# Sequence 0's norm, base and unit parts of the second attention, moved into the end of the first feed-forward

## Chip, core and metric

The kernel runs on one core of a Trainium2 chip, in one launch. Its engines work side by side, each through its own instructions in order, and wait for each other on semaphores: TensorE (PE in the rows, its weight loads PEld), VectorE (DVE), ScalarE (ACT), GpSimd (POOL) and SyncE, whose queue SP issues the DMA transfers. The metric is the device time of a whole execution in microseconds (us); lower is better.

## The reference

A transformer stretch on 16 sequences of 512 rows by 256, in float32, four layers with a residual each:

```python
x = x + attn_a(layernorm(x))   # 16 heads, strided and fixed masks
x = x + ffn(layernorm(x))      # 256 -> 704 -> 256, FP4 rounding in blocks of 16 on x, hidden and weights
x = x + attn_b(layernorm(x))   # 8 heads, cosine term beside the dot product
x = x + ffn(layernorm(x))
```

Of the second attention this matters: `qq` and `kq` are projections of the normed rows to 8 numbers for each head, and `fid = (qq . kq) / (|qq| |kq|)` is the cosine that goes through `fid * (1 + 0.1 sin(pi fid))` and is added to the scaled scores ahead of the softmax. So a sequence's rows must be normed, projected and scaled to unit length before its first cosine product.

## The kernel before

Four stages follow one another: `attention_a`, `prepare` with `ffn` ("f1"), `attention_b`, and `ffn` again ("f2"). Each is one block; all engines meet at a block's end, and SP comes to it only when its last store has landed. The rows of all sequences stay on chip in `xs` during f1, and f1 writes them to memory, from which `attention_b` reads them.

**The feed-forward.** `ffn` works on 4 tiles of 128 rows for each sequence s = 0..15; below, tile 14.1 is tile 1 of sequence 14. Each engine's `body(s)` runs through slots n. In slot n of sequence s PE does, in this order: `expand` to the gate (L1304) of tile s.n; `turn_hidden` (L1313) of the tile three back; `expand` to the up part (L1304) of tile s.n; `down` (L1321) of the tile three back; and `front_turn` (L1289), which turns the input of the tile two ahead into the PSUM bank `xT_bank`. That bank is a single one. ScalarE copies it out (`front_move`, L1237, the first thing of its next slot), then VectorE takes the difference (`front_low`, L1169, the first thing of its slot). In this text that pair is the tile's takeover; `s_xTm` counts it, and a tile's gate waits for its own takeover. After it VectorE does in a slot `hidden` (L1179 to L1191, which needs gate and up), `residual` (L1208) of the tile three back, the input's norm, scales or rounding for a sequence ahead, and `round_hidden` (L1199, L1202) of the tile before. ScalarE does after `front_move` the silu (L1245), `move_hidden` (L1260) of the tile three back, the input's magnitude (L1010) and `magnitude` (L1253) of the tile before. GpSimd divides and scales by the FP4 block scales (L1136 `f_hu`, L1144 `f_hq`, L955 `f_xu`, L961 `f_xq`). The last sequence has three further slots, 15.4 to 15.6, in which only the tiles behind are finished.

**The second attention.** `attention_b` runs `body(s)` for s = -2 to 16; in 16 slots of 4 steps each it works on sequence s and, at slots set by the list `B_JOBS`, prepares s + 1 and s + 2. For sequence 0 the bodies s = -2 and s = -1 have nothing else to cover this. One after the other come: loading the rows (L1542), statistics (L1685 to L1693), the power -0.5 on GpSimd (L1606), standardising on ScalarE (L1889), turning (jobs xT0 and xT1, L1977), the projection to the cosine's base (B0, L1984), its squares, their sums by head (N0, L1988), the power -0.5 of 64 sums a row on GpSimd (L1612), spreading it (L1776), turning it (G0, L1992), the product with the base (L1748), its half-precision high part (L1860) and low part (L1616), and eight transfers that place both parts in `units` (L1561), which GpSimd has zeroed before (L1675). Then `dots` (L2037) makes the first cosine products in slot 8 of body -1. ScalarE's sine (L1910) and VectorE's product (L1784) follow; PE does the Q, K and V projections in between.

Of the kernel before, what the change touches and what calls it, by code (L numbers as in the profile page):

```python
# [11 lines left out]
P = 128  # L12
# [625 lines left out]
def prepare(nc, ident, wguT, wdT, a, w, front):  # L638
# [5 lines left out]
    with ctx:  # L644
# [11 lines left out]
        u = sb("u", [P, 2, F])  # L656
        mag = sb("mag", [P, F])
# [355 lines left out]
def ffn(nc, tag, front, ident, wguT, wdT, x_from, x_to, kept):  # L1013
# [5 lines left out]
    with ctx:  # L1019
# [139 lines left out]

# [5 lines left out]
        def _(dve):  # L1165
# [45 lines left out]
            def body(s):  # L1211
                for n, t, behind in slots(s):
                    if n < TILES and has(s + (n + 1) // TILES):
                        front_low(s + (n + 1) // TILES if n == 3 else s, (n + 1) % TILES)
                    if t is not None:
                        hidden(s, t)
# [8 lines left out]
                    if behind(1):  # L1225
                        round_hidden(*behind(1))

# [6 lines left out]
        def _(act):  # L1234
# [27 lines left out]
            def body(s):  # L1262
                for n, t, behind in slots(s):
                    if n < TILES and has(s + (n + 1) // TILES):
                        front_move(s + (n + 1) // TILES if n == 3 else s, (n + 1) % TILES)
                    if t is not None:
                        do_silu(s, t)
                    if behind(3):
# [5 lines left out]
                    if behind(1):  # L1274
                        magnitude(*behind(1))

# [5 lines left out]
        def _(pe):  # L1282
# [40 lines left out]

            def body(s):
# [56 lines left out]
]  # L1381
B_OFFSET = {name: off for _, _, name, _, off in B_JOBS}
# [22 lines left out]
def b_bodies(engine, body, loop_from):  # L1405

    for s in range(-2, loop_from):
        body(s)
# [6 lines left out]
def attention_b(nc, s_passed, ident, consts, w, u, kept, front, x_from, x_to):  # L1415
    ctx = ExitStack()
    with ctx:
# [16 lines left out]
        stats = sb("stats", [P, 3, TILES, 6])  # L1434
        mv = sb("mv", [P, 3, TILES, 2])
        vare = sb("vare", [P, 3, TILES])
        rstd = sb("rstd", [P, 3, TILES])
        nmean = sb("nmean", [P, 3, TILES])
        shift = sb("shift", [P, 3, TILES])
        xh = sb("xh", [P, TILES, H])  # L1440
        xr = sb("xr", [P, TILES, H])
        xT = sb("xT", [P, KC, SEQ])
        zT = sb("zT", [P, KC, SEQ])
        base = sb("base", [P, SEQ])
        n2 = sb("n2", [P, 64])
        rn = sb("rn", [P, 64])
        rn8 = sb("rn8", [P, TILES * P])
        square = rn8
        hi = sb("hi", [P, SEQ], FP16)
        lo = sb("lo", [P, SEQ], FP16)  # L1450
        units = sb("units", [96, 2, B_HEADS, SEQ], FP16)
# [30 lines left out]
        s_ln = [sem(f"norm_steps{k}") for k in range(3)]  # L1482
        s_var = [sem(f"variance_ready{k}") for k in range(3)]
        s_rstd = [sem(f"rstd_ready{k}") for k in range(3)]
        s_xh = sem("xh_ready")
        s_xr = sem("residual_input_ready")
        s_job = sem("side_ready")
        s_free = {b: sem(f"side_free_{b}") for b in bank}
        s_sq = sem("squares_ready")
        s_rn = sem("inverse_norms_ready")  # L1490
        s_rn8 = sem("inverse_norms_spread")
        s_uhi = sem("unit_high_part_ready")
        s_ulo = sem("unit_low_part_ready")
        s_qs = sem("unit_parts_placed")
# [41 lines left out]
        def _(sp):  # L1536
# [36 lines left out]
            def body(s):  # L1573
                if has(s + 2):
                    load_next(s + 2)
                if has(s + 1):
# [23 lines left out]
        def _(pool):  # L1600
            tt = pool.tensor_tensor

            def rstd_of(q, k):
                pool.wait_ge(s_var[k], q + 1)
                wait(pool, s_standard[k], TILES * q)
                tt(out=rstd[:, k, :], in0=vare[:, k, :], in1=consts[:, 0:TILES], op=ALU.pow).then_inc(s_rstd[k], 1)  # L1606
                pool.wait_ge(s_rstd[k], 2 * q + 1)
                tt(out=shift[:, k, :], in0=nmean[:, k, :], in1=rstd[:, k, :], op=ALU.mult).then_inc(s_rstd[k], 1)
# [5 lines left out]
            def low_part(q):  # L1614
                pool.wait_ge(s_uhi, q + 1)
                tt(out=lo[:], in0=base[:], in1=hi[:], op=ALU.subtract).then_inc(s_ulo, 1)  # L1616
# [30 lines left out]
            def body(s):  # L1647
# [3 lines left out]
                if has(s + 1):  # L1651
# [3 lines left out]
                if has(s + 1):  # L1655
# [18 lines left out]
            for i in range(2):  # L1674
                pool.memset(units[:, i, :, :], 0.0)  # L1675
# [5 lines left out]
        def _(dve):  # L1681
            def steady(src, q, k):

                for t in range(TILES):
                    dve.bn_stats(out=stats[:, k, t, :], in_=src[:, t, :]).then_inc(s_ln[k], 1)  # L1685
                dve.wait_ge(s_ln[k], 8 * q + TILES)
                dve.sem_inc(s_passed, 1)
                for t in range(TILES):
                    dve.bn_aggr(out=mv[:, k, t, :], in_=stats[:, k, t, :]).then_inc(s_ln[k], 1)
                dve.wait_ge(s_ln[k], 8 * q + 2 * TILES)  # L1690
                wait(dve, s_rstd[k], 2 * q)
                dve.tensor_scalar(out=nmean[:, k, :], in0=mv[:, k, :, 0], scalar1=-1.0, scalar2=None, op0=ALU.mult)
                dve.tensor_scalar(out=vare[:, k, :], in0=mv[:, k, :, 1], scalar1=LN_EPS, scalar2=None,  # L1693
                                  op0=ALU.add).then_inc(s_var[k], 1)

            def statistics(q):
                dve.wait_ge(s_xin, 16 * q + 16)
# [112 lines left out]
            def body(s):  # L1810
                for n in range(B_SLOTS):
                    for j in range(4):
# [7 lines left out]
                        if job and has(s + B_OFFSET[job]):  # L1820
                            move_side(s, job)
                        if (n, j) == (4, 2) and has(s + 1):
# [25 lines left out]
        def _(act):  # L1848
            def move_side(s, job):
# [7 lines left out]
                if job == "G0":  # L1857
                    freed(act, s, job)
                    wait(act, s_qs, 128 * q)
                    act.activation(hi[:], base[:], ACT.Copy).then_inc(s_uhi, 1)  # L1860
# [26 lines left out]
            def standard(out, src, k, done):  # L1887
                for t in range(TILES):
                    act.activation(out[:, t, :], src[:, t, :], ACT.Identity, bias=shift[:, k, t:t + 1],  # L1889
                                   scale=rstd[:, k, t:t + 1]).then_inc(done, 1)  # L1890
# [37 lines left out]
            def body(s):  # L1928
                for n in range(B_SLOTS):
                    for j in range(4):  # L1930
# [9 lines left out]
                        if job and has(s + B_OFFSET[job]):  # L1940
# [17 lines left out]
        def _(pe):  # L1958
# [116 lines left out]
            def body(s):  # L2075
                jobs = {}
                for n, j, name in b_jobs(s):
                    jobs[n, j] = name
# [33 lines left out]
def program(nc, a, out):  # L2112
# [4 lines left out]
    with ExitStack() as whole:  # L2117
# [14 lines left out]
        with ExitStack() as half:  # L2132
            w = b_weights(lambda name, shape: half.enter_context(nc.sbuf_tensor("b_" + name, shape, FP32)))
            with ExitStack() as own:
# [3 lines left out]
                prepare(nc, ident, wguT, wdT, a, w, front)  # L2138
                ffn(nc, "f1", front, ident, wguT, wdT, None, x_before_b,
                    [(kept_gu, wguT[:].bitcast(FP32)), (kept_d, wdT[:])])  # L2140
            attention_b(nc, s_passed, ident, consts, w, u, [(f2_wguT[:].bitcast(FP32), kept_gu), (f2_wdT[:], kept_d)], front2,
                        x_before_b, x_after_b)
        later.append(whole.enter_context(nc.sbuf_tensor("xs2", [P, SEQS - 1, TILES, H], FP32)))
        ffn(nc, "f2", front2, ident, f2_wguT, f2_wdT, x_after_b, out, [])
# [88 lines left out]
```

## Time and profile before

| | us |
|---|---|
| median of 3 runs (lowest, highest) | 3550.76 (3546.57, 3551.16) |
| the profiled execution: its own time, its span | 3552.54, 3550.8 |
| PE busy, share of the span | 3070.4, 86% |
| VectorE busy | 2740.0, 77% |
| ScalarE busy | 2185.7, 62% |
| GpSimd busy | 1392.0, 39% |

The span runs from the first to the last recorded instruction of the profiled execution; its own time is that of the launch around it. Busy shares are means over stages that have different limits. PEclk in the profile is the clock that TensorE was granted, as a share of 2.4 GHz; it has two levels, 1.0 and 0.5 (1.2 GHz).

### The profile page before, as it was taken

To read this page: it belongs to the slowest core of one execution; us is meant where nothing else is said; L and a number is where in the kernel's file an instruction comes from. 1 tells how busy PE (TensorE), PEld (TensorE's weight loads), DVE (VectorE), ACT (ScalarE), POOL (GpSimd) and SP (SyncE) were. 2 spreads that over 40 slices of the span, in tenths; PEclk is the share of its full clock that TensorE was granted. 3 is DMA by queue.
4 is the path that set the end of the run, shared out by engine and by line. 5 is a ranking of instruction groups with operands and counts; after the bars stand their busy time and mean duration, and the time that the engine had idled before them with its cause. 6 is when DMAs were issued, how large, how long until landed. Compare 5 with 4: busy or idle time off the path is not lost. (4 is left out here: it accounts for less than half of the span.)

```text
span 3550.8 us, 70121 instructions
## 1 busy us (share of the span) xinstructions
PE 3070.4 (86%) x23640; PEld 2368.4 (67%) x23640; DVE 2740.0 (77%) x7014; ACT 2185.7 (62%) x5392; POOL 1392.0 (39%) x1102
## 2 busy tenths in 40 slices
PE   5899999989877999994888888888888886799998
PEld 4666666666656888883555565666565554688888
DVE  4676666666667999982788888887888886799997
ACT  3777777777762444331778777777777775344443
POOL 4324232232213555553224444333333343455554
PEclk9999999999996999997899899999999997899999
DMA  5354443535331000001444443444344443111000
GB/s 92 50 75 65 67 73 53 78 56 75 59 78 64 19 16 16 19 19 30 61 59 69 68 68 60 63 69 67 60 63 70 66 60 84 42 36 36 25 30 25
DMA packets 134181, 193.97 MB, mean 55 GB/s; under 512 B 15126, under 2 KB 81558, under 8 KB 133142
## 3 DMA queue, kind: packets, MB, share of 16 engines
q1 hardware_dynamic: 133830, 189.49, 31.4%
q8 instruction: 196, 3.21, 0.4%
q14 instruction: 155, 1.27, 0.2%
HBM read 45.65 MB, written 28.84 MB: 21 GB/s over the span
## 5 line engine op out<-in xcount | busy, mean ns | idle before, releaser
L476 ACT ACTIVATE a_probs<-a_probs,a_negmax 128x176 f32<-128x176 f32 (+4 forms) x1024 | 502.6, 491 | 250.9 <-DVE a_negmax L402 246.9
L402 DVE CUSTOM_DVE_ANT_0 a_probs<-a_mask,a_score 128x176 f32<-128x176 f32 (+4 forms) x1024 | 404.4, 401 | 308.3 <-PE a_turned L560 150.7
L560 PE MATMUL a_turned<-ident,a_probs 128*128 128x128 f32 (+1 forms) x2176 | 404.0, 280 | 51.7 <-DVE a_pT L411 25.6
L1792 DVE CUSTOM_DVE_ANT_0 b_u<-b_u,b_score 128x512 f32<-128x512 f32 x512 | 340.7, 681 | 139.4 <-PE b_score L2047 136.6
L1917 ACT ACTIVATE b_u<-b_u,b_negmax 128x512 f32<-128x512 f32 x512 | 367.0, 717 | 115.2 <-DVE b_negmax L1792 113.6
L1321 PE MATMUL f_y_bank<-f_wdT,f_hqT 128*128 128x256 f32 x1536 | 357.1, 382 | 40.4 <-ACT f_hqT L1260 36.6
L1784 DVE SCALAR_TENSOR_TENSOR b_u<-b_u,b_score 128x1024 f32<-128x1024 f32 x256 | 310.2, 1215 | 94.1 <-ACT b_u L1910 91.8
L1910 ACT ACTIVATE b_u<-b_score 128x1024 f32<-128x1024 f32 x256 | 262.1, 1024 | 164.8 <-PE b_score L2037 164.6
L2056 PE MATMUL b_turned<-ident,b_u 128*128 128x128 f32 x2048 | 324.3, 284 | 26.4 <-DVE b_pT L1798 20.2
L1321 PEld LDWEIGHTS f_y_bank<-f_wdT,f_hqT 128*128 128x128 f32 x1536 | 285.2, 190 | 88.7 <-issue 56.1
L1144 POOL TENSOR_TENSOR f_hq<-f_h_mark,f_nscale 128x704 f32<-128x704 f32 x128 | 177.6, 1387 | 407.0 <-DVE f_h_mark L1202 407.0
L560 PEld LDWEIGHTS a_turned<-ident,a_probs 128*128 128x128 f32 (+1 forms) x2176 | 236.7, 134 | 127.1 <-ACT a_probs L476 62.3
L2056 PEld LDWEIGHTS b_turned<-ident,b_u 128*128 128x128 f32 x2048 | 250.7, 145 | 98.1 <-issue 58.4
L1253 ACT ACTIVATE f_h_mag<-f_hu 128x704 f32<-128x704 f32 x128 | 100.9, 788 | 344.6 <-POOL f_hu L1136 344.6
L336 POOL COPY a_rec<-a_inv_sums 128x512 f32<-128x512 f32 x32 | 19.5, 611 | 703.4 <-DVE a_inv_sums L416 703.4
L2047 PE MATMUL b_score<-b_stack 96*128 96x512 f32 x512 | 271.7, 544 | 20.7 <-DVE b_u L1784 20.3
L1304 PE MATMUL f_gate<-f_wguT,f_xqT 128*128 128x352 f32 x1536 | 285.5, 336 | 0.0
L1304 PE MATMUL f_up<-f_wguT,f_xqT 128*128 128x352 f32 x1536 | 278.1, 330 | 0.0
L1304 PEld LDWEIGHTS f_gate<-f_wguT,f_xqT 128*128 128x128 f32 x1536 | 251.3, 194 | 0.2
L1304 PEld LDWEIGHTS f_up<-f_wguT,f_xqT 128*128 128x128 f32 x1536 | 245.3, 190 | 0.0
L1606 POOL TENSOR_TENSOR b_rstd<-b_vare,consts 128x4 f32<-128x4 f32 x48 | 48.7, 1015 | 471.0 <-DVE b_vare L1693 470.9
L411 DVE COPY a_pT<-a_turned 128x256 f32<-128x256 f32 (+3 forms) x512 | 223.8, 437 | 3.7 <-PE a_turned L560 1.4
(247 smaller groups left out, 7384.0 us busy)
## 6 DMA issues: line engine op xcount, KB each, us to landing
b_stack<-b_part SPq DMA_DIRECT2D x192, 256.0 KB, 8.3
a_stack_q<-a_part SPq DMA_DIRECT2D x192, 128.0 KB, 4.3
a_wide_k<-a_part SPq DMA_DIRECT2D x96, 164.0 KB, 7.8
a_stack_k<-a_part SPq DMA_DIRECT2D x96, 128.0 KB, 4.6
xs<-in_x_dram SPq DMA_DIRECT2D x16, 512.0 KB, 10.6
x_before_b<-xs SPq DMA_DIRECT2D x16, 512.0 KB, 2.9
b_xin<-x_before_b SPq DMA_DIRECT2D x16, 512.0 KB, 12.3
b_xres<-x_before_b SPq DMA_DIRECT2D x16, 512.0 KB, 3.9
```

Of the source, the lines that this page charges most:

```text
L402: dve.tensor_tensor_reduce(out=probs[:, n % 2, j, 0:keys(n)], in0=mask_of(n), in1=score[j][:, 0:keys(n)], scale=-1.0, scalar=3.0e38, op0=A ...
L411: dve.tensor_copy(pT[:, n % 2, j, 0:t, :], turned[0][:, 0:t, :]).then_inc(s_mv_v, 1)
L476: act.activation(probs[:, n % 2, j, 0:keys(n)], probs[:, n % 2, j, 0:keys(n)], ACT.Exp, bias=negmax[:, n, j:j + 1], scale=-1.0, accum_out= ...
L560: m = nc.tensor.transpose(turned[j % 2][0:rows, u, :], chunk(n, probs[:, n % 2, j, :], u), ident[:])
L1304: m = mm(dst[:, a, 0:HALF], xqT[:, i, k, t * P:(t + 1) * P], wguT[:, j, k, at:at + HALF], start=p == 0, stop=p == len(products) - 1)
L1321: m = mm(y_bank[:, 0:H], hqT[:, t % 2, c * P:(c + 1) * P], wdT[:, c, :], start=c == 0, stop=c == IC - 1)
L1784: dve.scalar_tensor_tensor(out=u[:, g, d, :], in0=u[:, g, d, :], scalar=10.0, in1=score[:, d, :], op0=ALU.add, op1=ALU.mult).then_inc(s_u, 1)
L1792: dve.tensor_tensor_reduce(out=u[:, n, j, :], in0=u[:, n, j, :], in1=score[:, j, :], scale=-0.05, scalar=3.0e38, op0=ALU.add, op1=ALU.min, ...
L1910: act.activation(u[:, g, d, :], score[:, d, :], ACT.Sin, scale=PI_IN).then_inc(s_sin, 1)
L1917: act.activation(u[:, n, j, :], u[:, n, j, :], ACT.Exp, bias=negmax[:, n, j:j + 1], scale=-1.0, accum_out=sums[:, c, t, j:j + 1]).then_inc ...
L2047: mm(score[:, j, :], stack[0:96, 0, c, j, t * P:(t + 1) * P], stack[0:96, 1, c, j, :], start=True, stop=True).then_inc(s_score, 1)
L2056: m = nc.tensor.transpose(turned[j % 2][:, t, :], u[:, n, j, t * P:(t + 1) * P], ident[:])
```

## The change

A class `BHead` holds the tiles, semaphores and steps that sequence 0's head of the second attention needs. `ffn` takes it as `head` and runs the steps in f1; f2 gets `None`. `attention_b` starts at body -1, without the jobs B0, N0 and G0 of sequence 0, uses `head`'s tiles and semaphores, and no longer zeroes `units` or loads sequence 0's rows, since these are read from `xs`.

- VectorE: statistics after 13.2; the base (B0) in 14.3, the bound on the sums (N0) in 15.0, both ahead of `hidden`; the product (G0) in slot 15.5, ahead of `residual`.
- GpSimd: `units` zeroed in eight pieces in the slots of sequences 4 and 5; the norm's power after 13.3; the power of the 64 sums in four quarters of 16 in 15.0 to 15.3, and the spreading, which VectorE did before, after the last; the low part in slot 15.5.
- ScalarE: standardising at the end of slot 14.0; xT moved in 14.1 and 14.2, squares in 14.3, each between the silu and `move_hidden`; the high part in slot 15.5, ahead of `move_hidden`.
- PE: xT0, xT1, B0, N0 in 14.1, 14.2, 14.3, 15.0, each into `xT_bank`, behind the gate and ahead of `turn_hidden`; G0 in slot 15.4, behind `down`. Each waits until the next tile's takeover has emptied the bank; the next `front_turn` waits until the job's result has been moved out.
- SP: the eight placing transfers between the store of sequence 14 and that of sequence 15.

`prepare` uses two of `head`'s tiles as its scratch in place of two of its own. `stats`, `mv` and the like become three tiles in place of one of three planes.

```diff
 # ffn, GpSimd
+                    if head and s in (4, 5):
+                        m = 4 * (s - 4) + n
+                        pool.memset(head.units[:, m // 4, 2 * (m % 4):2 * (m % 4) + 2, :], 0.0)
+                    if head and (s, n) == (SEQS - 3, 3):
+                        head.pool_norm(pool)
+                    if head and s == SEQS - 1 and n < 4:
+                        head.pool_inverse(pool, n)
+                    if head and (s, n) == (SEQS - 1, 3):
+                        head.pool_spread(pool)
+                    if head and (s, n) == (SEQS - 1, 5):
+                        head.pool_low(pool)
 # ffn, VectorE
+                    if head and (s, n) == (SEQS - 2, 3):
+                        head.vector_base(dve, xT_bank[:])
+                    if head and (s, n) == (SEQS - 1, 0):
+                        head.vector_norms(dve, xT_bank[:])
+                    if head and (s, n) == (SEQS - 1, 5):
+                        head.vector_units(dve, xT_bank[:])
                     if t is not None:
                         hidden(s, t)
...
+                    if head and (s, n) == (SEQS - 3, 2):
+                        dve.wait_ge(s_add, TILES)
+                        head.vector_statistics(dve, front.x_of(0))
 # ffn, ScalarE
+                    if head and (s, n) in ((SEQS - 2, 1), (SEQS - 2, 2)):
+                        head.scalar_input(act, xT_bank[:], n - 1)
+                    if head and (s, n) == (SEQS - 2, 3):
+                        head.scalar_square(act)
+                    if head and (s, n) == (SEQS - 1, 5):
+                        head.scalar_high(act)
                     if behind(3):
                         move_hidden(*behind(3))
...
+                    if head and (s, n) == (SEQS - 2, 0):
+                        head.scalar_standard(act, front.x_of(0))
 # ffn, PE
+            EARLY = {(SEQS - 2, 1): "xT0", (SEQS - 2, 2): "xT1", (SEQS - 2, 3): "B0", (SEQS - 1, 0): "N0",
+                     (SEQS - 1, 4): "G0"} if head else {}
+            def early(s, n):
+                job = EARLY[s, n]
+                pe.wait_ge(s_xTm, min(2 + tile(s, n), TILES * SEQS))
...
+                elif job == "B0":
+                    head.freed(pe, "xT0")
+                    head.freed(pe, "xT1")
+                    head.project(xT_bank[:])
+                elif job == "N0":
+                    pe.wait_ge(head.s_sq, 1)
+                    head.square_sums(xT_bank)
+                else:
+                    head.freed(pe, "N0")
+                    pe.wait_ge(head.s_rn8, 1)
+                    head.turn_norms(xT_bank)
                     if t is not None:
                         expand(s, t, 0)
+                    if (s, n) in EARLY and n < TILES:
+                        early(s, n)
                     if behind(3):
                         turn_hidden(*behind(3))
                     if t is not None:
                         expand(s, t, 1)
                     if behind(3):
                         down(*behind(3))
+                    if (s, n) in EARLY and n >= TILES:
+                        early(s, n)
+                    elif (s, n) in EARLY:
+                        head.freed(pe, EARLY[s, n])
 # ffn, SP
             for s in range(SEQS - ahead, SEQS):
+                if head and s == SEQS - 1:
+                    head.place_units(sp)
                 keep(s)
 # attention_b
-    for s in range(-2, loop_from):
+    for s in range(-1, loop_from):
...
-            for i in range(2):
-                pool.memset(units[:, i, :, :], 0.0)
...
+                    if s >= 0 or name not in B_EARLY:
+                        jobs[n, j] = name
```

Two of the new steps:

```python
    def pool_inverse(self, pool, quarter):
        at = slice(16 * quarter, 16 * quarter + 16)
        if quarter == 0:
            self.freed(pool, "N0")
        m = pool.tensor_tensor(out=self.rn[:, at], in0=self.n2[:, at],
                               in1=self.consts[:, 0:1].to_broadcast([P, 16]), op=ALU.pow)
        if quarter == 3:
            m.then_inc(self.s_rn, 1)

    def scalar_high(self, act):
        self.freed(act, "G0")
        act.activation(self.hi, self.base[:], ACT.Copy).then_inc(self.s_uhi, 1)
```

## Rows read from the trace of the kernel before

**Rows 1.** Busy time by stage: length, PE, PEld, DVE, ACT, POOL, PEclk, DMA.

```profile
1160.00:1560.00 400.00, 383.89 (x2259) 354.37 (x2258) 379.14 (x663) 163.53 (x269) 222.29 (x155) 1.00 0.05 18
...
1675.45:1712.14 36.69, 28.52 (x75) 12.79 (x75) 23.64 (x30) 22.92 (x29) 3.51 (x3) 0.73 0.38 50
```

**Rows 2.** Timeline at the seam: start, length, engine, line, output and inputs, idle before.

```profile
1627.35 0.42 DVE L1208 TENSOR_TENSOR xs<-f_y_bank,xs 128x256 f32<-128x256 f32 x1 [4.15 <-PE f_y_bank L1321]
...
1631.17 10.86 SPq L1542 DMA_DIRECT2D b_xin<-x_before_b  x2
1631.18 6.95 POOL L1675 MEMSET b_units<- 96x4096 f16 x2 [8.67 <-POOLq L1019]
...
1638.25 1.01 POOL L1606 TENSOR_TENSOR b_rstd<-b_vare,consts 128x4 f32<-128x4 f32 x1
...
1639.57 2.07 ACT L1889 ACTIVATE b_xh<-b_xin,b_shift,b_rstd 128x256 f32<-128x256 f32 x4 [15.23 <-POOL b_shift L1608]
...
1651.99 10.52 POOL L1612 TENSOR_TENSOR b_rn<-b_n,consts 128x64 f32<-128x64 f32 x1 [12.45 <-DVE b_n L1745]
...
1664.24 0.69 DVE L1748 TENSOR_TENSOR b_base<-b_base,b_spare 128x512 f32<-128x512 f32 x1 [1.27 <-PE b_spare L1992]
1664.96 0.63 ACT L1860 ACTIVATE b_hi<-b_base 128x512 f16<-128x512 f32 x1 [15.32 <-DVE b_base L1748]
...
1665.68 2.70 SPq L1561 DMA_DIRECT2D b_units<-b_hi  x4
...
1675.45 1.03 PE L2037 MATMUL b_score<-b_units 96*128 96x512 f16 x2 [11.25 <-DMA b_units<-b_lo]
```

**Rows 3.** Timeline of PE: the same job forms for later sequences, full clock.

```profile
1702.21 1.88 PE L1984 MATMUL b_spare<-b_xT,b_wq 128*128 128x512 f32 x4
...
1706.52 0.60 PE L1977 MATMUL b_turned<-ident,b_xh 128*128 128x128 f32 x4
...
1721.35 1.03 PE L1988 MATMUL b_spare<-b_sum,b_rn 128*128 128x16 f32 x8 [1.27 <-ACT b_rn L1855]
```

**Rows 4.** Timeline of PE in f1: gates of 14.1, 14.2, 15.1, and a down.

```profile
1560.29 2.17 PE L1304 MATMUL f_gate<-f_wguT,f_xqT 128*128 128x352 f32 x12
...
1566.13 2.83 PE L1321 MATMUL f_y_bank<-f_wdT,f_hqT 128*128 128x256 f32 x12 [1.09 <-ACT f_hqT L1260]
...
1568.93 2.16 PE L1304 MATMUL f_gate<-f_wguT,f_xqT 128*128 128x352 f32 x12
...
1591.39 2.17 PE L1304 MATMUL f_gate<-f_wguT,f_xqT 128*128 128x352 f32 x12
```

**Rows 5.** Timeline of VectorE in f1, around the takeovers (L1169).

```profile
1564.46 0.89 DVE L1199 SCALAR_TENSOR_TENSOR f_h_mark<-f_h_mag,f_hu 128x704 f32<-128x704 f32 x1 [2.92 <-issue]
...
1566.19 0.42 DVE L1169 TENSOR_TENSOR f_xqT<-f_xT_bank,f_xqT 128x256 fp32r<-128x256 f32 x1
...
1573.25 2.51 DVE L1202 SCALAR_TENSOR_TENSOR f_h_mark<-f_h_mag,f_h_mark 128x704 f32<-128x704 f32 x1
1575.68 0.41 DVE L1169 TENSOR_TENSOR f_xqT<-f_xT_bank,f_xqT 128x256 fp32r<-128x256 f32 x1
...
1593.52 0.42 DVE L1169 TENSOR_TENSOR f_xqT<-f_xT_bank,f_xqT 128x256 fp32r<-128x256 f32 x1
```

**Rows 6.** One statistics step of VectorE: stretch, length, busy (count), PEclk, DMA.

```profile
1684.36:1686.47 2.11, 1.93 (x12) 0.50 0.00 0
```

**Rows 7.** Timeline of f1's last slots, GpSimd and ScalarE.

```profile
1616.80 1.39 POOL L1136 TENSOR_TENSOR f_hu<-f_hid,f_inv 128x704 f32<-128x704 f32 x1
...
1618.97 0.79 ACT L1260 ACTIVATE f_hqT<-f_hT_bank 128x768 f32<-128x768 f32 x1
```

**Rows 8.** One line of GpSimd: a spreading copy in the first attention (min/median/max ns).

```profile
L336 POOL COPY a_rec<-a_inv_sums x32: 609/610/615, 81.2 to 1038.0; 128x512 f32<-128x512 f32 x32
```

**Rows 9.** Busy time in stretches of 5 us, columns as in rows 1.

```profile
1630.00:1635.00 5.00, 0.00 (x0) 0.00 (x0) 0.00 (x0) 0.00 (x0) 3.82 (x2) 0.70 0.40 125
...
1675.00:1680.00 5.00, 4.55 (x8) 1.82 (x9) 1.22 (x1) 1.02 (x1) 0.00 (x0) 0.52 0.00 0
```

More of the change, by code:

```diff
@@ L1381 @@
 ]
+B_EARLY = ("B0", "N0", "G0")
 B_OFFSET = {name: off for _, _, name, _, off in B_JOBS}
@@ L1433, in attention_b @@
         xres = sb("xres", [P, TILES, H])
[L1434 to L1440, printed above, removed]
+        stats = [head.stats] + [sb(f"stats{k}", [P, TILES, 6]) for k in (1, 2)]
+        mv = [head.mv] + [sb(f"mv{k}", [P, TILES, 2]) for k in (1, 2)]
+        vare = [head.vare] + [sb(f"vare{k}", [P, TILES]) for k in (1, 2)]
+        rstd = [head.rstd] + [sb(f"rstd{k}", [P, TILES]) for k in (1, 2)]
+        nmean = [head.nmean] + [sb(f"nmean{k}", [P, TILES]) for k in (1, 2)]
+        shift = [head.shift] + [sb(f"shift{k}", [P, TILES]) for k in (1, 2)]
+        xh, xT = head.xh, head.xT
         xr = sb("xr", [P, TILES, H])
-        xT = sb("xT", [P, KC, SEQ])
         zT = sb("zT", [P, KC, SEQ])
-        base = sb("base", [P, SEQ])
-        n2 = sb("n2", [P, 64])
-        rn = sb("rn", [P, 64])
+        base, n2, rn = head.base, head.n2, head.rn
         rn8 = sb("rn8", [P, TILES * P])
         square = rn8
-        hi = sb("hi", [P, SEQ], FP16)
-        lo = sb("lo", [P, SEQ], FP16)
-        units = sb("units", [96, 2, B_HEADS, SEQ], FP16)
+        hi, lo, units = head.hi, head.lo, head.units
         part = sb("part", [P, 2, 2, SEQ], FP32R)
@@ L1481, in attention_b @@
         s_kept = sem("kept_weights_back")
[L1482 to L1485, printed above, removed]
+        s_ln = [head.s_ln] + [sem(f"norm_steps{k}") for k in (1, 2)]
+        s_var = [head.s_var] + [sem(f"variance_ready{k}") for k in (1, 2)]
+        s_rstd = [head.s_rstd] + [sem(f"rstd_ready{k}") for k in (1, 2)]
+        s_xh, s_job, s_free = head.s_xh, head.s_job, head.s_free
         s_xr = sem("residual_input_ready")
[L1487 to L1494, printed above, removed]
+        s_sq, s_rn, s_rn8 = head.s_sq, head.s_rn, head.s_rn8
+        s_uhi, s_ulo, s_qs = head.s_uhi, head.s_ulo, head.s_qs
         s_hi = sem("high_part_ready")
@@ L1575, in body @@
                     load_next(s + 2)
-                if has(s + 1):
+                if has(s) and has(s + 1):
                     place_units(s + 1)
@@ L1615, in low_part @@
                 pool.wait_ge(s_uhi, q + 1)
-                tt(out=lo[:], in0=base[:], in1=hi[:], op=ALU.subtract).then_inc(s_ulo, 1)
+                tt(out=lo, in0=base[:], in1=hi, op=ALU.subtract).then_inc(s_ulo, 1)
             def add_row1(s):
@@ L1650, in body @@
                     residual(s - 2)
-                if has(s + 1):
+                if has(s) and has(s + 1):
                     inverse_norms(s)
@@ L1654, in body @@
                     add_row2(s - 1)
-                if has(s + 1):
+                if has(s) and has(s + 1):
                     low_part(s + 1)
@@ L1684, in steady @@
                 for t in range(TILES):
-                    dve.bn_stats(out=stats[:, k, t, :], in_=src[:, t, :]).then_inc(s_ln[k], 1)
+                    dve.bn_stats(out=stats[k][:, t, :], in_=src[:, t, :]).then_inc(s_ln[k], 1)
                 dve.wait_ge(s_ln[k], 8 * q + TILES)
@@ L1819, in body @@
                         job = MOVES.get((n, j))
-                        if job and has(s + B_OFFSET[job]):
+                        if job and has(s + B_OFFSET[job]) and (s >= 0 or job not in B_EARLY):
                             move_side(s, job)
-                        if (n, j) == (4, 2) and has(s + 1):
+                        if (n, j) == (4, 2) and has(s) and has(s + 1):
                             spread_norms(s + 1)
@@ L1888, in standard @@
                 for t in range(TILES):
-                    act.activation(out[:, t, :], src[:, t, :], ACT.Identity, bias=shift[:, k, t:t + 1],
-                                   scale=rstd[:, k, t:t + 1]).then_inc(done, 1)
+                    act.activation(out[:, t, :], src[:, t, :], ACT.Identity, bias=shift[k][:, t:t + 1],
+                                   scale=rstd[k][:, t:t + 1]).then_inc(done, 1)
             def normalise(q):
@@ L1939, in body @@
                         job = MOVES.get((n, j))
-                        if job and has(s + B_OFFSET[job]):
+                        if job and has(s + B_OFFSET[job]) and (s >= 0 or job not in B_EARLY):
                             move_side(s, job)
@@ L2133, in program @@
             w = b_weights(lambda name, shape: half.enter_context(nc.sbuf_tensor("b_" + name, shape, FP32)))
+            head = BHead(nc, half, w, consts, ident)
             with ExitStack() as own:
```

146 lines of the change are left out of this document (129 added, 17 removed).

## Prediction

> **What bounds the kernel now.** I read the busy times by stage first, then the timeline of all engines at the seam between f1 and the second attention, then each engine's own timeline in f1's last tiles. In f1 PE is the bound, with VectorE close behind: 383.9 and 379.1 of 400.0 us at full clock [rows 1]. Whatever is added to either there is paid, unless it meets a gap. At the seam nothing is bound by throughput. f1's last residual ends at 1627.77, its store lands, SP issues its next transfer at 1631.17, and the first cosine product starts at 1675.45 [rows 2]. In these 44.28 us the steps follow one another, one engine at a time; the power on GpSimd alone takes 10.52. So this time is a chain with nothing beside it, and everything behind it starts when it ends.
>
> **What goes.** After the change the first instruction of PE behind the meeting is the cosine product itself, if its operands have landed. GpSimd's first stood 0.01 behind SP's [rows 2]; I give PE 0.1. Removed: 44.2 us, if f1 ends when it did. The rest of the sum is how much later it ends.
>
> **Tile 14.1.** PE's gate starts at 1560.29 and ends at 1562.46 [rows 4]. Behind it now stands a wait until the *next* tile's takeover has emptied the bank; PE's hidden turns, up part and down queue behind it, and VectorE and ScalarE wait for these. VectorE takes 14.2 over only at 1566.19, since it waited 2.92 us ahead of its rounding at 1564.46 for a chain that starts with its own scales (GpSimd's division, ScalarE's magnitudes) [rows 5]. Two edits make this later. The statistics, 2.11 us [rows 6], stand behind 13.2, and up to that wait VectorE has no gap, so the chain moves by all of it. ScalarE then puts 2.07 of standardising [rows 2] between that tile's magnitude and its own half of the takeover. The magnitude is there at about 1564.4; 1564.4 + 2.11 + 2.07, plus two halves of the takeover of 0.42 each (ScalarE's taken like VectorE's), is 1569.4. So PE waits 6.9. It idled 1.09 ahead of this tile's down anyway [rows 4], and the turning itself costs 0.60 [rows 3]: **+6.4**.
>
> **Tile 14.2.** The up part of 14.1 ended at 1566.13 - 1.09 = 1565.04, 2.58 behind its gate [rows 4]. Now it ends at 1569.4 + 0.6 + 2.58 = 1572.6, and only there can VectorE go on. From one takeover to the next it needs 9.49 there, its input's rounding included [rows 5], so the bank is empty at 1582.1. The gate of 14.2 ends at 1568.93 + 6.4 + 2.16 = 1577.5. The wait is 4.6, the turning 0.6: **+5.2**.
>
> **Tiles 14.3 and 15.0.** No input step of VectorE is left, so I take the pattern of 15.1: gate to 1593.56 [rows 4], takeover to 1593.94 [rows 5], a wait of 0.4. The projection costs 1.88 and the sums 1.03, as the same forms do later [rows 3]: +2.3 and +1.4, **+3.7**. Base, squares and bound on the sums run while PE does turns and up part; were that cover gone, they would add about 2.
>
> **The last slots.** The tile behind is turned in slot 15.5 only after G0, and G0 waits for the spread norms. GpSimd's last division ends at 1618.19 [rows 7]. A quarter of the power costs between 10.52 / 4 = 2.6 and, interpolated between 4 columns (1.01) and 64 (10.52) [rows 2], 2.9; I take 2.9. The spreading is put at 0.61, from a copy of the same size [rows 8]. G0 then starts at 1621.7. From there turning 0.6, product 0.69, high part 0.63 [rows 2], then `move_hidden` 0.79 [rows 7], with 0.3 for handovers: 1624.7. Before, that move ended at 1619.76, and its down and all of the last tile stand behind it: **+5.0**. The other three quarters lie in gaps of GpSimd, whose result is needed three tiles later; uncovered, 8.7.
>
> **At no cost.** Zeroing is 6.95 in eight pieces of 0.87 [rows 2]; GpSimd is busy 222 of 400 us there [rows 1]. Uncovered, 7.0. The norm's power (1.01) runs under ScalarE's two magnitudes; late, it would add about 1. The placing: from its first issue to the first product passed 9.8 us [rows 2]; now from the high part (about 1623.8 by the old clock, 12.4 us ahead of the meeting) there is room, and SP's store of sequence 15 stands behind eight issues that end before its residual does. If they land late, the first product waits up to 10.
>
> **The clock.** PE's products ended just before f1's last residual started, at 1627.35; in the five us from 1630 the granted clock averages 0.70, so it fell to half at about 1632, 4.7 us behind them. When work came back at 1675.45, the five us from 1675 still averaged 0.52: it rose at about 1679.8, after 4.35 us of nearly unbroken products [rows 2, 9]. The new waits are 6.9, 4.6 and about 4 us long, as long as that, so I charge each with 4.35 us at half clock, which is 2.2 lost: **+6.6**. Bounds: nothing, if the clock holds; 12, if PE, never busy for long in the last slots, makes its last two downs at half clock (2 x 2.83 more [rows 4]). The Trainium skill, "TensorE: Matmul & The Clock Gate", section "HAM oscillation — how this bites in real kernels", says that waits between bursts of products put the array back to its lower rate, and that each burst then starts cold. This speaks against putting waits into a stage that is now at full clock all along; by it all three are paid, as above, and without it the sum would come out 6.6 lower. The trace shows the fall and the rise at the seam, and none in f1 from 1160 to 1560 [rows 1], where no such wait exists.
>
> **The sum.** 6.4 + 5.2 + 3.7 + 5.0 + 6.6 = 26.9 later; 44.2 - 26.9 = 17.3 us gained. The span goes from 3550.8 to 3533.5, the profiled execution's own time from 3552.5 to 3535.2. The median of the runs lies 1.8 below that time, so I predict **3533 us** for it.
>
> **Rivals.**
> - *The bank is empty in time.* Should the takeovers not be late, only jobs and last slots remain: 0.6 + 0.6 + 1.9 + 1.0 + 5.0 = 9.1, a gain of 35, 3516 us. For it: 14.3 and 15.0 come close to that. Against: the takeover of 14.2 lay 3.7 behind the gate before anything was added.
> - *GpSimd holds VectorE up.* One rounding of VectorE takes 2.51 instead of 0.89 [rows 5]. If that is the price of GpSimd working beside it, zeroing in a stage where VectorE has 5% free costs its 7.0, and the quarter in 15.0, the last tile with a wait for the takeover, 2.9: a gain of 7, 3543 us. Against: VectorE may pay only for some forms, and catches up where PE is ahead. The Trainium skill, "SBUF — State Buffer", section "SBUF: two separate sides", says that these two engines lock a shared pair of ports for a whole instruction; whether a power or a zeroing does so no row here shows.
> - *The cosine stage gets longer.* From the first cosine product to the first scores pass 36.69 us at a mean clock of 0.73, with PE busy 28.5 [rows 1]. It starts after a wait, as before; were it at half clock throughout, PE's part would grow by 0.73 / 0.5, 13 us: a gain of 4, 3547 us, no change.
> - *TensorE stays at half clock in f1* (slower). If the first wait drops the clock and the smaller waits behind it keep it there, each of the six tiles from 14.2 to 15.3 costs one more tile time, 7.5 us (three lie between 1568.93 and 1591.39 [rows 4]): 45 and 6 for the last slots beside the 20.3, 71 in all, 27 us slower, 3578 us. It decides from 3.2 such tiles on, (44.2 - 20.3) / 7.5. Against: work without a break raised the clock at the seam in 4.35 us, and a tile of f1 is such work.
>
> **Chances and range.** Forecast 0.60, bank in time 0.13, GpSimd 0.10, longer cosine stage 0.10, half clock 0.07. A measurement of this kernel can tell about 0.2%, 7.1 us, from no change: 3543.7 to 3557.9 is the same. Faster: 0.60 + 0.13, and of the GpSimd and cosine cases, which end at that edge, 0.06 and 0.03: 0.82. Same: the rest of these two, 0.11. Slower: 0.07. The forecast's own range is 3526 (the clock holds) to 3541 (its upper bound, and 2 for lost cover). The range goes down to 3518, short of the bank case, and up to 3545, over the GpSimd case and part of the cosine case; what is left out, most of the first rival and the last, is 2 in 10.
>
> **What would show it.** Right: after the meeting the first product of `dots` comes at once, about 17 us earlier than 1675.45; gates of 14.2 and 15.1 are about 8 and 20 us late (clock included); a PE wait in each of 14.1 and 14.2, ended by VectorE's takeover, of 5 to 7 us; a wait of 4 in slot 15.4, ended by GpSimd's copy; a granted clock of 0.5 behind them. Wrong: if f1's last residual is much less or more than 27 late, a wait or the clock term was missized; if it is right and the gain is not, the second attention's first bodies have another limit, a late landing or the clock.

## The result and the profile after

The changed kernel takes 3535.19 us (median of 6 runs, 3528.28 to 3539.49), the kernel before 3548.66 (6 runs, 3545.89 to 3555.07). The ratio is 0.9962, 95% interval 0.9949 to 0.9975: faster by 0.4%. Line numbers below are those of the changed kernel; behind an edit they move by a few.

The seam, timeline of all engines, as [rows 2]:

```profile
1662.38 0.42 DVE L1363 TENSOR_TENSOR xs<-f_y_bank,xs 128x256 f32<-128x256 f32 x1 [4.11 <-PE f_y_bank L1493]
1662.90 0.37 SPq L1253 DMA_DIRECT2D x_before_b<-xs  x1
1666.20 0.37 SPq L1732 DMA_DIRECT2D b_xin<-x_before_b  x1
1666.22 0.14 PEld L2225 LDWEIGHTS b_score<-b_units 96*128 96x128 f16 x2 [4.28 <-issue]
1666.25 1.01 PE L2225 MATMUL b_score<-b_units 96*128 96x512 f16 x2 [3.90 <-PEq L1161]
```

PE's first cosine product starts 0.05 us behind SP's first issue and waits for no transfer. From f1's last residual to it pass 3.87 us, where 48.10 passed [rows 2]: 44.23 are gone. But that residual starts at 1662.38 and not at 1627.35. Where f1 lost them, on PE (as [rows 4]):

```profile
1569.79 2.17 PE L1476 MATMUL f_gate<-f_wguT,f_xqT 128*128 128x352 f32 x12
1577.97 1.11 PE L1083 MATMUL f_xT_bank<-ident,b_xh_xT 128*128 128x128 f32 x4 [6.01 <-DVE f_xqT L1324]
1578.88 1.48 PE L1485 MATMUL f_hT_bank<-ident,f_hq 128*128 128x128 f32 x6
...
1592.51 0.87 PE L1083 MATMUL f_xT_bank<-ident,b_xh_xT 128*128 128x128 f32 x4 [4.44 <-DVE f_xqT L1324]
...
1602.52 1.98 PE L1092 MATMUL f_xT_bank<-b_xh_xT,b_wqk 128*128 128x512 f32 x4 [0.43 <-DVE f_xqT L1324]
...
1612.24 1.07 PE L1106 MATMUL f_xT_bank<-b_sum,b_hi_lo 128*128 128x16 f32 x8 [0.43 <-DVE f_xqT L1324]
...
1648.95 1.08 PE L1132 MATMUL f_xT_bank<-ident,b_hi_lo 128*128 128x128 f32 x4 [4.19 <-POOL b_hi_lo L1126]
...
1652.37 5.44 PE L1493 MATMUL f_y_bank<-f_wdT,f_hqT 128*128 128x256 f32 x12 [1.05 <-ACT f_hqT L1424]
```

The five jobs stand where the diff puts them, behind waits of 6.01, 4.44, 0.43, 0.43 and 4.19 us. Behind the first the turn of the hidden values takes 1.48 us (0.82 at full clock), behind the last a down takes 5.44 (2.83 in [rows 4]). The clock says why; busy time by stretch, columns as in [rows 1]:

```profile
1160.00:1560.00 400.00, 379.51 (x2220) 350.35 (x2219) 378.76 (x652) 162.82 (x269) 224.04 (x160) 0.99 0.05 18
...
1575.60:1582.40 6.80, 4.43 (x18) 4.44 (x19) 1.92 (x3) 4.58 (x9) 2.73 (x2) 0.51 0.00 0
1592.70:1596.10 3.40, 3.40 (x16) 3.40 (x16) 0.00 (x0) 1.93 (x3) 2.29 (x2) 0.52 0.00 0
1647.30:1657.50 10.20, 7.50 (x22) 6.11 (x23) 1.46 (x2) 1.43 (x2) 3.94 (x4) 0.51 0.24 37
1600.00:1640.00 40.00, 39.14 (x230) 35.81 (x229) 24.54 (x47) 13.32 (x20) 21.17 (x13) 1.00 0.08 27
...
1288.90:1292.30 3.40, 2.88 (x7) 2.37 (x8) 3.33 (x5) 0.38 (x1) 2.59 (x2) 0.52 0.00 0
```

The clock is at half around each of the three long waits, and at full between 1600 and 1640 in spite of the two short ones. The first row holds something else: 0.99 and 379.5 us of PE where [rows 1] have 1.00 and 383.9. Tile starts of the two traces side by side give the places, tiles 5.1 (last row) and 6.1, behind which the gates of 5.2 and 6.2 are late. The timeline shows what stands there (GpSimd and VectorE at one of the eight zeroing steps, then PE in 5.1 and in 6.1):

```profile
1301.43 1.39 POOL L1280 TENSOR_TENSOR f_hu<-f_hid,f_inv 128x704 f32<-128x704 f32 x1
1302.76 0.95 POOL L1305 MEMSET b_units<- 96x1024 f16 x1
...
1302.02 1.73 DVE L1341 TENSOR_SCALAR f_nscale<-f_amax 128x44 f32<-128x44 f32 x1
1302.79 0.99 DVE L1343 TENSOR_SCALAR f_amax<-f_amax 128x44 f32<-128x44 f32 x1
...
1289.42 4.31 PE L1493 MATMUL f_y_bank<-f_wdT,f_hqT 128*128 128x256 f32 x12 [2.54 <-ACT f_hqT L1424]
...
1322.87 4.51 PE L1493 MATMUL f_y_bank<-f_wdT,f_hqT 128*128 128x256 f32 x12 [2.49 <-ACT f_hqT L1424]
```

VectorE's small scale step ends only when GpSimd's division *and* the zeroing behind it end. It takes 1.73 us beside four of the eight steps, two ahead of each place. In 5.1 PE then waits 2.54 us for moved hidden values (1.09 in [rows 4] at the same step of another tile), and the down behind that wait runs at half clock.

The spans add up so (before to after, in us, from the starts of gate parts; 4.0 stands for the gate of tile 4.0): f1's start +1.82; tiles 0.0 to 4.0 +0.86; **4.0 to 8.0 +4.93**; 8.0 to 13.0 +0.92; 13.0 to 14.1 +0.97; **14.1 to 15.1 +17.61**; 15.1 to 15.3 nothing; **15.3 to the last residual +7.92**; **to the first cosine product -44.23**; from there to the end -4.70. Sum -13.9, as 3550.8 and 3536.9.

The rival of a longer cosine stage is out: the first scores (PE, `b_score` from `b_stack`) start 36.01 us behind the first cosine product, where they started 35.48 behind it, and the granted clock of the first 36.69 us there is 0.73, as in [rows 1].

### The profile page after: what moved, and what is told of

It is laid out like the page before. It is cut to its first block and busy times, and to the rows that moved or that the text cites. A ratio compares the mean times of both kernels' runs of the same rounds, so it can differ in the third digit from the quotient of the medians.

```text
span 3536.9 us, 70129 instructions
## 1 busy us (share of the span) xinstructions
PE 3079.9 (87%) x23640; PEld 2373.5 (67%) x23640; DVE 2739.8 (77%) x7013; ACT 2186.5 (62%) x5392; POOL 1391.3 (39%) x1112
```

## Experiments

The table has the marks of each profiled execution: gate part of 4.0 to that of 8.0, of 14.1 to that of 15.1, of 15.3 to the start of f1's last residual; then the time from the first cosine product to the span's end, and the median with its ratio to runs of the kernel before on the same chip. The marks are the sharp reading: the time behind the first cosine product varies by 12 us, although all these kernels execute the same instructions there, and blurs the medians.

| kernel | 4.0-8.0 | 14.1-15.1 | 15.3-residual | product-end | median (runs) | ratio, 95% |
|---|---|---|---|---|---|---|
| before | 125.35 | 31.10 | 21.66 | 1875.35 | | |
| changed | 130.28 | 48.71 | 29.58 | 1870.65 | 3535.19 (6) | 0.9962, 0.9949-0.9975 |
| again | 129.56 | 48.18 | 29.38 | 1868.04 | 3530.12 (5) | 0.9956, 0.9943-0.9968 |
| zero | 124.46 | 47.72 | 29.30 | 1863.04 | 3524.66 (5) | 0.9944, 0.9931-0.9957 |
| power | 128.44 | 49.73 | 26.47 | 1872.58 | 3526.64 (5) | 0.9951, 0.9938-0.9963 |
| up | 129.14 | 41.57 | 28.67 | 1864.16 | 3526.64 (5) | 0.9954, 0.9941-0.9968 |
| fill | 129.52 | 44.99 | 26.42 | 1868.69 | 3525.30 (5) | 0.9948, 0.9936-0.9961 |
| last | 129.47 | 47.89 | 22.13 | 1875.03 | 3524.05 (5) | 0.9947, 0.9933-0.9961 |
| best | 124.44 | 46.89 | 22.15 | 1868.13 | 3515.66 (5) | 0.9921, 0.9908-0.9933 |
| bestfill | 124.44 | 48.17 | 22.14 | 1864.00 | 3517.22 (5) | 0.9925, 0.9912-0.9937 |
| aside | 125.39 | 48.69 | 29.56 | 1870.66 | 3530.70 (7) | 0.9956, 0.9941-0.9972 |
| best2 | 125.39 | 40.70 | 22.14 | 1865.42 | 3507.85 (4) | 0.9895, 0.9878-0.9912 |

**again**, the changed kernel as it is, in another execution.

> The changed kernel once more, unedited. If the two steps of about 3 us by which f1 falls behind the kernel before at the gates of tiles 5.2 and 6.2 come from the zeroing, they stand at the same tiles again, each with a TensorE wait of about 2.5 us ahead of a down and a granted clock of 0.5 behind it. If they are drift of that one execution, they stand elsewhere or nowhere. Delay of the gate of 15.1 beyond that of 14.1: 17.6 again. Time 0.9962 of before, within 0.0013.

The late gates of 5.2 and 6.2 recur (129.56), as do the two other stretches. They belong to the kernel and not to one execution.

**zero**, the zeroing elsewhere.

```diff
-  if head and s in (4, 5):
-      m = 4 * (s - 4) + n
-      pool.memset(...m...)
+  if head and (s, n) in ((SEQS - 2, 1), (SEQS - 2, 2)):
+      for m in range(4 * n - 4, 4 * n):
+          pool.memset(...m...)
```

> Zeroing moved out of sequences 4 and 5, as four pieces each behind the divisions of 14.1 and 14.2, where GpSimd idled 7 us in the changed kernel's trace. Theory (zeroing holds VectorE's small scalings up, VectorE falls behind, TensorE then waits 2.5 us and loses its clock): the two steps at 5.2 and 6.2 go, the gate of 13.0 comes about 5 us earlier, nothing new in 14.1 and 14.2, time about 3530 us, 5 below the changed kernel. Rival (the steps are f1's own drift): the gate of 13.0 stays where it was and the time stays within 1.5 us of the changed kernel's.

125.35 before, 124.46 here: the late gates are gone, and the wait in 5.1 is what it was. PE's timeline:

```profile
1282.51 2.83 PE L1493 MATMUL f_y_bank<-f_wdT,f_hqT 128*128 128x256 f32 x12 [1.09 <-ACT f_hqT L1424]
```

So the zeroing caused them; which way, the run called aside tells. The 0.9 us that this stretch is shorter than before is something else, a step at 7.3 that the kernel before had in its profiled execution (see the sum below).

**power**, the quarters of the norms one to two tiles earlier.

```diff
-  if head and s == SEQS - 1 and n < 4:
-      head.pool_inverse(pool, n)
-  if head and (s, n) == (SEQS - 1, 3):
+  if head and (s, n) in QUARTERS:   # (14,3): 0, 1; (15,0): 2; (15,1): 3
+      for quarter in QUARTERS[s, n]:
+          head.pool_inverse(pool, quarter)
+  if head and (s, n) == (SEQS - 1, 1):
       head.pool_spread(pool)
```

> The four quarters of the power moved one to two tiles earlier on GpSimd: two behind the division of 14.3, one in 15.0, the last and the spreading in 15.1. Theory (the last slots are long because G0 waits for the last quarter and the clock falls in that wait): no wait in slot 15.4, the last two downs at 2.8 us each, and from the gate of 15.3 to the last residual 22.3 us instead of 29.6, so 7 us below the changed kernel, about 3528. Rival (only the wait itself goes, the slots stay slow, or GpSimd's wait for the sums holds its scaling of 14.3 up): 4 us or less.

The wait for GpSimd's copy is gone, but only 3.1 us come back (29.58 to 26.47), as the rival had it. VectorE's, ScalarE's and PE's timelines, last slots:

```profile
1641.15 0.89 DVE L1360 SCALAR_TENSOR_TENSOR f_h_mark<-f_h_mag,f_h_mark 128x704 f32<-128x704 f32 x1
1641.96 0.68 DVE L1137 TENSOR_TENSOR b_base<-b_base,f_xT_bank 128x512 f32<-128x512 f32 x1
...
1642.68 0.63 ACT L1141 ACTIVATE b_hi_lo<-b_base 128x512 f16<-128x512 f32 x1 [2.54 <-DVE b_base L1137]
...
1644.15 4.51 PE L1496 MATMUL f_y_bank<-f_wdT,f_hqT 128*128 128x256 f32 x12 [4.33 <-ACT f_hqT L1427]
```

A wait of 4.33 us took its place. VectorE's product of base and norms (slot 15.5) stands in its order behind the rounding of 15.3 (slot 15.4), ScalarE's high part waits for it, and the moved hidden values behind that.

**last**, the same and that product one slot earlier.

```diff
-  if head and (s, n) == (SEQS - 1, 5):
+  if head and (s, n) == (SEQS - 1, 4):
       head.vector_units(dve, xT_bank[:])
```

> The kernel with the earlier quarters of the norms (two behind the division of 14.3, one in 15.0, the last and the spreading in 15.1), and in addition VectorE's product of base and spread norms one slot earlier, ahead of the rounding of tile 15.3. Theory (in the run with early quarters the wait had moved from GpSimd into VectorE's own order, where that product stood behind the rounding of 15.3): TensorE's wait of 4.33 us for the moved hidden values of 15.2 goes, gate part of 15.3 to the last residual falls from 26.5 us to 22 to 23 (21.7 before the change and 0.6 for the transposes of the spread norms). Rival (it is GpSimd's rounding chain of 15.3 or ScalarE that sets these slots): the stretch stays above 26, with a wait of 3 us or more behind another instruction.

22.13 us, as expected and 0.47 above the kernel before, and on PE's timeline a wait of 1.68 in place of 4.33:

```profile
1641.69 2.83 PE L1496 MATMUL f_y_bank<-f_wdT,f_hqT 128*128 128x256 f32 x12 [1.68 <-ACT f_hqT L1427]
```

VectorE's order was the limit.

**up**, PE's first four jobs behind the up part, and the steps on ScalarE and VectorE that answer to them behind `move_hidden` and `hidden`.

```diff
-  if (s, n) in EARLY and n < TILES:
-      early(s, n)
   if behind(3):
       turn_hidden(*behind(3))
   if t is not None:
       expand(s, t, 1)
+  if (s, n) in EARLY and n < TILES:
+      early(s, n)
```

> The jobs xT0, xT1, B0 and N0 stand behind the up part instead of behind the gate; ScalarE moves xT and makes the squares behind move_hidden, VectorE makes the base and the bound behind hidden. Theory (most of the cost of 14.1 and 14.2 is that the up part, and with it VectorE's next step, queues behind TensorE's wait for the takeover): waits of about 3.4 in 14.1 and 1.3 in 14.2, none in 14.3 and 15.0, the gate of 15.1 about 8 us later than that of 14.1 demands instead of 17.6, so 9 us below the changed kernel, about 3526. Rival (VectorE with 9.5 us between two takeovers is the limit there whatever the order): the waits only move, 3 us or less.

41.57 us, 7.1 saved: the waits overlap PE's own up part now, and those in 14.3 and 15.0 are gone. That is 10.5 above the kernel before, where 8 was expected; the wait in 14.2 is 1.88 and not 1.3, and the clock still falls. PE's timeline at 14.1:

```profile
1570.41 1.11 PE L1083 MATMUL f_xT_bank<-ident,b_xh_xT 128*128 128x128 f32 x4 [3.44 <-DVE f_xqT L1324]
1571.38 5.38 PE L1493 MATMUL f_y_bank<-f_wdT,f_hqT 128*128 128x256 f32 x12
```

The wait that is left, 3.44 us, still puts the down behind it to half clock.

**fill** adds 40, 30 and 28 products that nobody reads, in the time of the three long waits.

```diff
   job = EARLY[s, n]
+  if job in FILL:   # {"xT0": 40, "xT1": 30, "G0": 28}
+      pe.wait_ge(s_hid, ...)
+      for _ in range(FILL[job]):
+          nc.tensor.transpose(up[:, 0, HALF:HALF + P], ident[:], ident[:])
```

> The changed kernel with 40, 30 and 28 added 128x128 transposes whose results nobody reads, on TensorE just ahead of its three longest new waits (for the first and second input parts in tiles 14.1 and 14.2, and for the spread norms in slot 15.4). They stand in time in which TensorE waits anyway and take no wait away. Theory (a wait of a few us also lowers the granted clock, and the work behind it then runs at half speed): the granted clock stays near 1.0 through the seam and the last slots, the products behind the waits run at their full-speed times (turn of the hidden values under 1, up part near 3.0, down part near 1.9 us), 14.1 to 15.1 falls from 48.5 to some 44.5 us, gate part of 15.3 to the last residual from 29.4 to some 27, together 6 to 7 us. Rival (the clock is no term, waits alone made the 17.6 us and the 7.9 us): both stretches stay at 48.5 and 29.4 within 0.5, or grow by what the added transposes overrun.

PE's timeline at 14.1 and in the last slots, and under it busy time and clock from 14.1 to 1640 (columns as in [rows 1]):

```profile
1566.92 4.53 PE L1507 MATMUL f_up<-ident 128*128 128x128 f32 x40
1573.11 0.66 PE L1083 MATMUL f_xT_bank<-ident,b_xh_xT 128*128 128x128 f32 x4 [1.66 <-DVE f_xqT L1324]
1573.60 0.82 PE L1485 MATMUL f_hT_bank<-ident,f_hq 128*128 128x128 f32 x6
...
1643.22 2.83 PE L1493 MATMUL f_y_bank<-f_wdT,f_hqT 128*128 128x256 f32 x12 [1.58 <-ACT f_hqT L1424]
```

```profile
1560.00:1640.00 80.00, 74.47 (x470) 68.67 (x468) 49.88 (x85) 26.34 (x40) 41.99 (x27) 1.00 0.04 14
```

The clock is 1.00 in these 80 us, and the down in the last slots takes 2.83 where it took 5.44. The stretches are 3.2 to 3.7 us (from 48.18 and 48.71) and 3.0 to 3.2 us (from 29.38 and 29.58) shorter, although PE does more and what is left of each wait ends for the same reason. So the half clock behind the waits was worth 6.2 to 6.9 us.

**aside** leaves the zeroing at its tiles, but each step waits for VectorE's next reciprocal.

```diff
       m = 4 * (s - 4) + n
+      pool.wait_ge(s_inv, TILES * s + n + 2)
       pool.memset(head.units[...], 0.0)
```

> The changed kernel with the eight zeroing steps at the same tiles (4.0 to 5.3), of the same size, but each waits for VectorE's reciprocal of the next tile before it starts, so that it runs behind VectorE's two small tensor-scalar steps and not beside them. Theory (the zeroing costs because it holds up these two steps, 0.8 us to 1.7 us, which makes the divided input and the moved hidden values late): the tensor-scalar steps beside it stay at 0.84 us or less, the steps of 2.9 and 3.1 us at tiles 5.2 and 6.2 go, gate part of 13.0 at 404 us behind the start (406 to 413 with them), some 5 us less in all. Rival (GpSimd's own time is what is short, and 0.95 us more of it in a tile delays its scaling wherever it stands): the steps stay within 1 us of 2.9 and 3.1.

4.0 to 8.0 takes 125.39, as before the change, with the same eight zeroing steps, and the late gates of 5.2 and 6.2 are gone. The timeline, VectorE and GpSimd:

```profile
1266.40 0.84 DVE L1342 TENSOR_SCALAR f_nscale<-f_amax 128x44 f32<-128x44 f32 x1
...
1267.86 0.95 POOL L1306 MEMSET b_units<- 96x1024 f16 x1 [0.66 <-DVE f_inv L1347]
...
1268.18 0.89 DVE L1355 SCALAR_TENSOR_TENSOR f_h_mark<-f_h_mag,f_hu 128x704 f32<-128x704 f32 x1
```

So GpSimd had the time; what cost was the moment. Up to 0.9 us of the cost may be left: this execution has one step of that size at 5.3, as best2 has, and zero and best have none in this stretch. The median and the mark at 13.0 (406.39 us behind f1's start, 404 was expected) do not show the 5 us: tiles 0.0 to 4.0 differ by up to 3.4 us between executions, and the end by more. The expected 404 came from one execution's luck there.

**best** joins zero, power, last and up. **bestfill** adds to it 20 and 11 unread products behind the up parts of 14.1 and 14.2, written to the gate's bank once the silu has read it.

> All four edits together: zeroing behind the divisions of 14.1 and 14.2, the head's TensorE jobs behind the up part, early quarters, and VectorE's product one slot earlier. Theory (the terms are separate places and add): no steps at tiles 5.2 and 6.2 (gate part of 13.0 at 404 us behind the start), 14.1 to 15.1 in 41 to 43 us, gate part of 15.3 to the last residual in 22 to 23, together 18 to 20 us less than the changed kernel, some 3512 us. Rival (the zeroing and the early quarters now both crowd GpSimd in tiles 14.1 to 15.1, so the gate parts there wait for its divisions): 14.1 to 15.1 back at 46 or more, some 3517 us.

> The four edits together and 20 and 11 added 128x128 transposes whose results nobody reads, on TensorE behind the up parts of 14.1 and 14.2, ahead of the waits for the first two input parts. Theory (the clock is a term of its own): the down part of 14.1 runs at full speed (1.9 us in place of 5.4), 14.1 to 15.1 is 3 to 4 us shorter than without the added transposes, 38 to 39. Rival: the granted clock falls in spite of them or is no term, and the stretch is as long as without them or longer.

For best, the rival: 14.1 to 15.1 takes 46.89 us. GpSimd, VectorE and PE:

```profile
1583.34 3.62 POOL L1307 MEMSET b_units<- 96x1024 f16 x4
...
1582.60 4.40 DVE L1344 TENSOR_SCALAR f_nscale<-f_amax 128x44 f32<-128x44 f32 x1
1583.36 3.67 DVE L1346 TENSOR_SCALAR f_amax<-f_amax 128x44 f32<-128x44 f32 x1
...
1597.08 0.44 PE L1464 MATMUL f_xT_bank<-ident,f_xq 128*128 128x128 f32 x2 [2.63 <-DVE b_base L1097]
```

Four zeroing steps in a row hold VectorE's 0.19 us step for 4.40. In zero, with the zeroing at the same place and PE's jobs ahead of the up part, that step came behind them and took 0.19. In bestfill the added products themselves waited 3.58 us for the silu, so they filled nothing ahead of the first job; the run says nothing on the clock.

**best2** joins aside, power, last and up.

> The zeroing as in the run before (each step behind the next tile's reciprocal), with the head's TensorE jobs behind the up part, the early quarters, and VectorE's product one slot earlier. Theory (in the first kernel with all edits, the four zeroing steps in a row behind the divisions of 14.1 and 14.2 held VectorE's tensor-scalar steps for 3.6 us each; away from there, the terms add): VectorE's tensor-scalar steps in 14.1 to 14.3 stay under 1 us, 14.1 to 15.1 in 41 to 43 us, gate part of 15.3 to the last residual in 22 to 23, no steps at 5.2 and 6.2, together 18 to 20 us less than the changed kernel, 3508 to 3513 us. Rival (the seam is held by something else, the early quarters' powers above all): 14.1 to 15.1 at 46 or more.

40.70 (41 to 43 was expected), 22.14 and 125.39: the terms add, and this is the fastest kernel here, 3507.85 us, ratio 0.9895 (0.9878 to 0.9912). Of the 9.6 us that its 14.1 to 15.1 still has over the kernel before, part is the half clock behind the first wait:

```profile
1570.43 4.51 PE L1497 MATMUL f_y_bank<-f_wdT,f_hqT 128*128 128x256 f32 x12 [0.31 <-ACT f_hqT L1428]
```

## Why the prediction was right, and where not

**What goes**: 44.2 predicted, 44.23 measured. The placing was in time.

**Tile 14.1**: a wait of 6.9 predicted, 6.01 measured. The bank is empty 8.1 us behind the gate's start (1577.90 - 1569.79), not 9.1: the statistics (2.11 taken, 3.05 in this trace) had already made that gate late, by the 0.97 between 13.0 and 14.1. Without the clock the tile costs 5.36 more than before (fill: 14.00 from gate to gate, 8.64 in [rows 4]), 6.4 was predicted. **14.2**: 4.6 and 4.44. **14.3 and 15.0**: +3.7 and +3.59, with the waits of 0.4 as taken.

**The last slots**: +5.0, and 2.2 for the clock, predicted; 7.92 measured, of which 4.76 are left without the half clock (fill). A quarter takes 2.89, the spreading 0.61, as taken; GpSimd's timeline of the changed kernel:

```profile
1645.24 2.89 POOL L1119 TENSOR_TENSOR b_rn<-b_n,consts 128x16 f32<-128x16 f32 x1
```

That a GpSimd step earlier would not give it all back, since VectorE's order stands right behind, was not in the prediction.

**The clock**: +6.6 predicted, 6.2 to 6.9 by fill. The sum is met better than its parts: 4.4 was taken for the first two waits and 3.2 to 3.7 measured, 2.2 for the last and 3.0 to 3.2 measured. The Trainium skill, "TensorE: Matmul & The Clock Gate", section "HAM oscillation — how this bites in real kernels", has it that a wait between bursts puts the array to its lower rate and the next burst starts cold. The three long waits agree, while the waits of 0.43 in 14.3 and 15.0, at 1.00, do not pay, as the prediction had left them unpaid. The rival of a clock that stays at half through f1 is refuted by the same 1.00.

**The step that failed** is "At no cost", on the zeroing: "GpSimd is busy 222 of 400 us there", so 6.95 us were taken as hidden. They cost 4.93, and 3.1 to 4.9 over the six executions that zero in that way (4.0 to 5.2 without the step of 0.9 at 7.3, which the kernel before and the changed one have and the other five have not). A busy share of 56% was the wrong thing to read, as GpSimd's time was not what was short (aside). What counted was which instruction of VectorE lies beside each step. The zeroing prolonged VectorE's scale steps, these made the division, the magnitudes and ScalarE's move late, and PE, with no reserve, waited 2.5 us twice, some 1.4 more than in other tiles each time, and lost as much again at half clock (4.31 for a down of 2.83). This was the rival "GpSimd holds VectorE up", in its first half, at 4.9 and not 7.0. The Trainium skill, "SBUF — State Buffer", section "SBUF: two separate sides", gives the rule: a VectorE instruction in a mode with two ports, or with two inputs from SBUF (these only against a GpSimd instruction that reads SBUF), shuts out GpSimd and is shut out by it, for whole instructions. The rows agree: the one-input scale step is held by the zeroing (1.73); the rounding with two inputs is not (0.89 beside 0.95 in aside); it is by a GpSimd scaling that reads (2.51 in [rows 5], beside one of 2.45 that starts at 1572.56). That the scale step runs in a mode with two ports no row shows. The prediction had cited that section and left the zeroing open.

**The sum**: f1's last residual is 35.0 later, of which 1.8 is its start; 26.9 was predicted. The 6.3 between are the zeroing (4.9), the 0.97 of statistics, two steps of 0.9 at tiles 3.3 and 11.3 where PE meets a late takeover (one stands at 7.3 in the kernel before), 0.7 in the last slots, less 2.1 in 14.1 to 15.1. Those steps of 0.9 come and go: again, the same kernel, has none. In the twelve traces each of them stands behind a tile in which VectorE's second scale step, mostly 0.17 us, starts together with GpSimd's division of the input and takes 1.97 to 1.98. The kernel before, timeline of GpSimd, VectorE and PE ahead of 7.3:

```profile
1342.00 1.94 POOL L955 TENSOR_TENSOR f_xu<-f_xh,f_x_inv 128x1024 f32<-128x1024 f32 x1
1342.01 1.98 DVE L1188 TENSOR_SCALAR f_amax<-f_amax 128x44 f32<-128x44 f32 x1
...
1358.52 0.41 PE L1289 MATMUL f_xT_bank<-ident,f_xq 128*128 128x128 f32 x2 [0.92 <-DVE f_xqT L1169]
```

Behind the first cosine product 4.70 came back. That nearly offset the zeroing, so that the time came out 2 us from the forecast: the mechanisms were right, the closeness was not earned. The gain was 13.5 us where 17.3 was predicted; the median of the kernel before is 2.1 lower over the six runs than over the three that the forecast started from, which also brought the time nearer to it. Why the same instructions behind that product take 1863 to 1875 us from one execution to another stays open. The traces show that the time in which the granted clock is at half there goes with it, 244 to 247 us in the three shortest (zero, up, bestfill) and 281 to 285 in the two longest (before, last). That is not all of it, since the changed kernel has 285 and is 4.7 shorter than before.

## What to carry to other kernels

Work is hidden when the place it goes to has no partner that shares something with it: ask for each moved step which instruction of the other engine lies beside it, not how busy its own engine is. In a stage at full clock, price a wait of TensorE with the half clock behind it, and put jobs with a late operand behind its own work, not ahead. When a wait is taken away, read the order on the next engine first; the second wait is often already there.

## What the hardware showed that was not expected

- A VectorE step of 0.19 us took 0.84 beside a GpSimd division, 1.73 with one zeroing step of 0.95 behind that, and 4.40 with four: in these rows VectorE did not get its turn between GpSimd instructions that follow without a gap.
- A power on GpSimd goes by columns with little fixed cost: 1.01 us for 4 [rows 2], 2.89 for 16, 10.52 for 64 [rows 2].
- Behind a wait of TensorE of 2.54 us, in a stage that had been at full clock, the granted clock was 0.52, the lower of its two levels.
